# Cross-attention and quantised FFN: two constant fills moved off VectorE, and the context loads issued from another engine at another place

### What does this kernel compute?

```python
def reference(x, ctx_512, w_gate, w_up, w_down):
    x = x + xattn(layernorm(x), ctx_512, ctx_512)   # 32 query heads, 8 kv heads, D=16
    x = x + ffn(layernorm(x), w_gate, w_up, w_down)
    return x

def xattn(q, k, v):
    scores = einsum('bkgsd,bktd->bkgst', qh, kh) / 4
    return einsum('bkgst,bktd->bkgsd', softmax(scores), vh)

def ffn(x, w_gate, w_up, w_down):
    gate, up = mx_linear(x, w_gate), mx_linear(x, w_up)   # both operands quantised
    return mx_linear(silu(gate) * up, w_down)
```

### What does the change do?

The zeros of `va` are filled by GpSimd behind its identity matrices instead of by VectorE. The ones of the three `kT` buffers are written by the Scalar engine (scale 0, bias 1, from any finite input) behind its first three weight loads instead of by VectorE. The context of batch 0 is issued by SyncE behind the first load of x, as it was. The context of batch b+1 is issued by the Scalar engine, right behind the last term of the last query group of batch b, and no longer by SyncE in its step order.

```diff
 sync:
     sp.dma_start(xr[:, 0], x[0]...).then_inc(x_loaded[0], 16)
+    sp.dma_start(qc[:, :, E:QW], ctx[0]...).then_inc(ctx_loaded, 16)
     for s in range(FIRST, LAST):
-        b = early(s, LAG_STATS)
-        if b is not None:
-            if b >= 1:
-                sp.wait_ge(q_transposed, 3 * b)
-                sp.wait_ge(va_set, NC * b)
-            sp.dma_start(qc[:, :, E:QW], ctx[b]...).then_inc(ctx_loaded, 16)
 gpsimd:
+    gp.memset(va[:, :, :, :, :], 0.0).then_inc(va_zero, 1)
     pool.wait_ge(va_zero, 1)
 scalar, q_term:
+                if term == 2 and last == QW // P and b + 1 < B:
+                    act.wait_ge(q_transposed, 3 * (b + 1))
+                    act.wait_ge(va_set, NC * (b + 1))
+                    act.dma_start(qc[:, :, E:QW], ctx[b + 1]...).then_inc(ctx_loaded, 16)
 scalar, behind the first load_weights:
+            act.wait_ge(id_one, 1)
+            for i in range(3):
+                sc.activation(kT[i][KROWS:MROWS, :, :].rearrange("p h s -> p (h s)"),
+                              ident[KROWS:MROWS, 0:1].broadcast_to([MROWS - KROWS, KV * S]),
+                              ACT.Copy, scale=0.0, bias=1.0).then_inc(k_ones, 1)
 vector:
-            ve.memset(va[:, :, :, :, :], 0.0).then_inc(va_zero, 1)
-            for i in range(3):
-                ve.memset(kT[i][KROWS:MROWS, :, :], 1.0).then_inc(k_ones, 1)
```

More of the change, by code:

```diff
@@ L330, in _ @@
             sp.dma_start(xr[:, 0], x[0].rearrange("(c p) e -> p c e", p=P)).then_inc(x_loaded[0], 16)
+            sp.dma_start(qc[:, :, E:QW], ctx[0].rearrange("(c p) e -> p c e", p=P)).then_inc(ctx_loaded, 16)
             for s in range(FIRST, LAST):
-                b = early(s, LAG_STATS)
-                if b is not None:
-                    if b >= 1:
-                        sp.wait_ge(q_transposed, 3 * b)
-                        sp.wait_ge(va_set, NC * b)
-                    sp.dma_start(qc[:, :, E:QW], ctx[b].rearrange("(c p) e -> p c e", p=P)).then_inc(ctx_loaded, 16)
                 b = early(s, LAG_STATS + 1)
@@ L505, in q_term @@
                               ACT.Copy).then_inc((q_one, q_two, abank_read)[term], 1)
+                if term == 2 and last == QW // P and b + 1 < B:
+                    act.wait_ge(q_transposed, 3 * (b + 1))
+                    act.wait_ge(va_set, NC * (b + 1))
+                    act.dma_start(qc[:, :, E:QW], ctx[b + 1].rearrange("(c p) e -> p c e", p=P)).then_inc(ctx_loaded, 16)
             def attended(s):
```

### What did one profiled run look like?

The page is one execution under the profiler, slowest core; times in us unless marked ns, Lnnn a source line. Parts: engine busy times, 40 slices in busy tenths (PEclk is TensorE's granted clock), DMA queues, the critical chain, the costliest instruction groups (busy, mean ns, idle before and its releaser), DMA issues.

```text
span 610.6 us, 10415 instructions
## 1 busy us (share of the span) xinstructions
PE 469.8 (77%) x3293; PEld 238.8 (39%) x3344; DVE 523.3 (86%) x1020; ACT 352.4 (58%) x641; POOL 322.1 (53%) x364
## 2 busy tenths in 40 slices
PE   0414556467777789998999999899999989987785
PEld 0212333223333345454544545454444544442231
DVE  8995999999857589989989997999999887787763
ACT  1653444258757747765865686566565677643221
POOL 3784665565523055436545653654555466566643
PEclk9999999998889989999999999999999999998877
DMA  5397698821915925295263509226250000000000
GB/s 193 125 189 168 151 168 186 199 75 35 144 32 67 94 60 89 30 132 74 42 77 91 75 14 148 50 24 64 39 67 18 2 23 18 2 19 18 17 18 18
DMA packets 61878, 46.68 MB, mean 76 GB/s; under 512 B 3712, under 2 KB 52608, under 8 KB 61824
## 3 DMA queue, kind: packets, MB, share of 16 engines
q1 hardware_dynamic: 55168, 33.04, 35.2%
q10 hardware_dynamic: 6656, 12.98, 7.1%
HBM read 33.55 MB, written 12.06 MB: 75 GB/s over the span
## 4 chain that ended last, share of the span: by engine, by line
PE 39%; DVE 21%; issue 13%; POOL 9%; ACT 8%; DMA 4%; ACTq 2%; SPq 2%; POOLq 0%; DVEq 0%; another core or an unknown queue 0%
PE abank L871 7%; DVE nm L630 6%; PE wabs L927 6%; PE scores L803 5%; PE scores L821 5%; PE gate_ps L885 5%; PE up_ps L894 5%; DVE wmax L606 3%; DVE ffn L684 3%; POOL ffn L411 2%; ACTq L523 2%; ACT pt L493 2%; ACT qTs L504 2%; DVE ffn L676 2%; POOL ffn L452 2%
## 5 line engine op out<-in xcount | busy, mean ns | idle before, releaser
L630 DVE TENSOR_REDUCE nm<-scores 128x2 f32<-128x512 f32 x256 | 172.5, 681 | 32.7 <-PE scores L803 31.7
L493 ACT ACTIVATE pt<-scores 128x512 f32<-128x512 f32 x256 | 150.5, 595 | 40.2 <-PE scores L821 35.6
L411 POOL TENSOR_TENSOR ffn<-ffn,u_inv 128x512 fp8e4<-128x512 f32 x64 | 67.2, 1049 | 137.0 <-DVE u_inv L616 137.0
L803 PE MATMUL scores<-kT,qT 96*128 96x256 bf16 x512 | 109.7, 304 | 31.9 <-ACT pt L493 24.7
L821 PE MATMUL scores<-qT,kT 99*128 99x512 bf16 x256 | 101.7, 397 | 3.6 <-DVE nm L630 2.2
L803 PEld LDWEIGHTS scores<-kT,qT 96*128 96x128 bf16 x512 | 50.5, 107 | 79.3 <-ACT pt L493 40.0
L452 POOL TENSOR_TENSOR ffn<-ffn,u_exp 128x512 bf16<-128x512 fp8e4 x64 | 67.0, 1048 | 26.7 <-DVE ffn L741 24.3
L420 POOL TENSOR_TENSOR ffn<-ffn,wscale 128x1024 bf16<-128x1024 bf16 x24 | 45.7, 1902 | 58.0 <-DVE ffn L690 58.0
L927 PE MATMUL wabs<-wT,ffn 128*128 128x512 bf16 x239 | 65.9, 391 | 11.5 <-ACT ffn L552 8.0
L871 PE MATMUL abank<-pt,va 128*32 128x256 f32 x1024 | 71.5, 398 | 1.5 <-ACT qTs L504 1.0
L894 PE MATMUL up_ps<-wT,ffn 128*128 128x512 bf16 x243 | 65.2, 388 | 4.5 <-DVE ffn L750 3.8
(11 more groups left out here) (80 smaller groups left out, 730.0 us busy)
## 6 DMA issues: line engine op xcount, KB each, us to landing
qT<-q_scratch SPq DMA_DIRECT2D x96, 128.0 KB, 5.6
q_scratch<-qTs SPq DMA_DIRECT2D x8, 960.0 KB, 9.0
xr<-in_x SPq DMA_DIRECT2D x8, 512.0 KB, 8.1
out<-xr SPq DMA_DIRECT2D x16, 256.0 KB, 2.1
xr<-in_L_ffn_w_gate ACTq DMA_DIRECT2D x6, 512.0 KB, 4.4
kT<-q_scratch SPq DMA_DIRECT2D x48, 64.0 KB, 6.3
xr<-in_L_ffn_w_up ACTq DMA_DIRECT2D x5, 512.0 KB, 6.7
xr<-in_L_ffn_w_down ACTq DMA_DIRECT2D x5, 512.0 KB, 5.6
```

The source lines that it names most:

```text
L411: gp.tensor_tensor(blocks(u8), blocks(u[v % 2]), spread(u_inv[:, :]), ALU.mult, saturate=False).then_inc(u8_done, 1)
L493: sc.activation(pt[g % 2][:, tc, hp * 512:hp * 512 + 512], s_bank["exp", 4 * g + n][:, :], ACT.Exp, scale=float(D) ** -0.5).then_inc(exp_d ...
L630: ve.tensor_reduce(nm[:, b % 2, c, h:h + 2], scores, AX.X, ALU.max, negate=True).then_inc(max_done, 1)
L803: last = te.matmul(s_bank["max", 4 * g + n][:, j * S:j * S + S], qT[b % 2][0:KROWS, G * kv + 2 * hp + j, c * P:c * P + P], kT[b % 3][0:KRO ...
```

### How fast was the old version?

| what | value |
|---|---|
| time, median of 3 | 610.93 us (609.81 to 611.48) |
| profiled execution: time, span | 612.38 us, 610.6 us |
| busy share of the span | PE 77%, DVE 86%, ACT 58%, POOL 53% |
| DVE busy in 0 to 55 us | 44.59 of 55.00 us |
| DVE busy in 55 to 100 us, DMA share there | 43.14 of 45.00 us, 0.85 |
| ACT copy-like operation, 128x512 f32, 128x1024 f32 | 597 ns, 1027 ns |
| ACT's table load at the start | 2.29 us, takes 1.28 us |
| issue of a context load, x8, min/median/max | 368/424/7052 ns |

### What was predicted before the run?

It took VectorE's fills to bound the start and batch 1's late context the second stretch; 2.0 + 5.1 = 7.1 us, less 0.3 us for DMA traffic, gave 604.1 us, between 600.5 and 608.0.

### Faster or slower?

Change in run time: -1.2%.

The kernel after takes 604.18 us (median; 600.07 to 605.06) where the kernel before takes 610.37 us beside it: ratio 0.988, 95% interval 0.9838 to 0.9922, so 1.2% faster. Its profiled execution took 603.94 us with a span of 601.8 us.

What follows compares the result with a forecast made beforehand.

Steps and rivals of the forecast that it cites:

- a sum of 7.1 us less 0.3: Whole forecast: 2.0 us from the fills plus 5.1 us from the context, 0.3 us lost to DMA traffic.
- The fills, counted as 2.0 us: Start: without its fills VectorE takes the first weight maximum near 7.2 instead of 9.54 us; at most 2.3, counted 2.0.
- The price of the fills: Start: ones cost the Scalar engine about 1.9 us each, hidden before its weight work near 11 us; GpSimd's fill hides too.
- The context, counted as 5.1 us: Batch 1's context, issued near 31 us, lands early; the weight chunk's absolute values move from 53.10 to 47.95 us.
- the 0.3 us that the prediction let go to the DMA traffic: Deduction from the 7.1 us sum, because DMA traffic moves earlier with everything else.
- The way to the other side: Scalar engine's issue blocks like one of SyncE's (7.05 us) while feeding TensorE, leaving about 612 us; slower given 0.05.
- Passed on to the end: Behind the second stretch VectorE is busy 43.14 of 45.00 us, so an earlier start reaches the end, not absorbed.

### Why was the prediction right?

The time was right, and so was the cause: two waits at the start, the fills in front of the first weight chunk and the late context of batch 1, were taken out, and what they were worth reached the end. The first scores, TensorE's first products of keys and queries, stood at 57.36 us before; they came 3.5 us earlier with the fills moved alone, 3.7 and 4.2 us in two traces with the context moved alone, and 7.1 to 7.2 us with both: in the traces the parts add. The times agree with this only in part. The fills alone took the kernel from 610.6 to 608.19 us (ratio 0.9935), both together from 610.74 to 603.18 us (0.9882). The context alone had 0.9942 over twelve executions, with which the parts add, and 0.9896 over five on another chip, with which they do not. The prediction had a sum of 7.1 us less 0.3. Two terms of that sum were mis-sized, the fills about 1.6 us too low and the context 0.9 to 1.5 us too high; that the errors cancelled is luck.

- **The fills, counted as 2.0 us, were worth 3.6.** The prediction let VectorE start when the first chunk lands, and took that as 7.2 us, from the median landing of 6.5 us over the first two chunks; for the first load alone the same view of before gives 5.3 us. The first of them landed 5.18 us after its issue, so the first weight maximum stands at 5.93 instead of 9.54 us. The median over the two is still 6.3 us after the change: two loads of 512 KB that are under way together do not land together, and the chain waits for the first alone.
- **The price of the fills was right.** The prediction had 1.9 us for each fill of ones on the Scalar engine and said that they hide. They took 1888 ns each at the median and ended at 9.09 us, 0.61 us before that engine had anything else to do. That is little room: with the fills moved alone, where the first chunk landed 0.3 us sooner, it was 0.30 us. The zeros took GpSimd 1.81 us where VectorE had taken 1.76. All four fills of VectorE have records of 1.76 us, for 128 x 2048 fp32 as for 3 x 2048 bf16, and cost it more than that: the three of ones started at 3.47, 5.61 and 7.75 us, 2.14 us apart. The Trainium skill, "VectorE: DVE Perf Modes", section "Zero memsets can be issued as uint32 (trn2)", says that a memset takes one cycle per element whatever the type; on the type the trace agrees, with 1.76 us for 2048 elements of either. Neither the narrow type nor the few partitions made the fills of ones cheap.
- **The context, counted as 5.1 us, brought 5.1 us to the weights and 3.6 to 4.2 us to the first scores.** The prediction took the next bound of the weight chunk (GpSimd's product, ready at 47.95 us) for the next bound of the whole. With the context moved alone that chunk stood at 47.98 us, as computed. But the first scores need the key and query rows read back from the scratch as well, and with the context gone TensorE waited for those: 1.34 us in the kernel after, on key rows that landed 11.84 us after their last issue. Before, the last key rows landed near 52.5 us, about 0.2 us ahead of the context, whose wait hid them. The step that failed is the silent one, that no second transfer stood close behind the first: the 0.3 us that the prediction let go to the DMA traffic were to cover what cost 0.9 to 1.5 us. Holding back the 512 KB load of x beside the read-backs moved the first scores up by another 1.1 us, 0.9 of it by the key rows' landing, and the kernel took 602.27 us; the rest of the 11 us was not taken apart.
- **What made the context late was its place behind the store and its read-backs.** With the fills moved and the context issued by SyncE at the new moment, ahead of the store of the queries, the weight chunk stood at 44.40 us, as in the kernel after, and the first scores 6.27 us earlier than before; 3.5 of these are the fills', so the place brought 2.7 of the context's 3.6 us there. The kernel took 605.93 us. Issuing from the Scalar engine adds the other 0.9 us in the traces, where the store goes out and lands sooner; in the times this is not told apart. The Trainium skill, "DMA: Bandwidth & Descriptors", section "Issuing engines are not separate DMA queues", says that transfers issued on several engines run on the same 16 DMA engines, and that a second issuing engine saves only issue time: the context landed in 2.1 us from SyncE and in 2.2 us from the Scalar engine, which agrees; in the old place it took 9.14 us. For the store behind it the second issuer saved more than issue time: with both on SyncE the store went out 0.44 us later and then took 6.8 instead of 5.5 us to land, and no run takes that apart.
- **The way to the other side did not come.** The prediction feared an issue that blocks the Scalar engine as one of SyncE's had blocked for 7.05 us. The seven issues on the Scalar engine took 375 to 390 ns each.
- **"Passed on to the end" holds within what a single execution can show.** The prediction argued that VectorE, busy 43.14 of 45.00 us behind the start, passes an earlier start on. Over the runs the gain by the ratio follows the lead at the first scores: 4.0 us for a lead of 3.5 (fills alone), 3.5 for 4.2 (context alone, twelve executions), 6.5 for 6.3 (context by SyncE), 7.3 for 7.15 (the kernel after), 8.9 for 8.2 (with the load of x held back as well). The exception is the context alone over five executions, 6.3 us for 3.7. The leads in the traces drift by up to 1.6 us through the attention stage (7.2 us at batch 0, 5.6 us at batch 7 in the kernel after; 3.6 and 4.2 us with the fills alone) and jump in the last 50 us, where the granted clock was 0.83 in the trace of before and 0.93 in that of after. So the 8.8 us between the two spans are not the change's worth; 7.2 to 7.3 us by the two ratios (0.9882 and 0.988), or 6.2 to 7.6 us by the medians, are. What the lead loses or gains on the way in each trace was not taken apart by an experiment.

### What carries over to other kernels?

When a wait is taken out, list everything else that the waiting operation needs, with its landing time: the gain ends at the second latest, and a transfer that landed just in time before is the first candidate. A median landing over several loads is not the landing of the first one; take it from the chain of waits, or give the term a range that reaches down to it. A load that does not depend on the work in front of it in its issuer's order should be issued when its buffer comes free. Here that place was worth more than the engine that issues it, 2.7 against 0.9 us at the first scores, but a transfer set ahead of others on one engine can delay those (here the read-backs by 1.70 us).

### What did the runs show of the hardware?

Twelve read-backs of 128 and 64 KB, over rows of 512 bytes, issued in 5.8 us by the kernel after, had the last of them land 11.84 us after its issue. Between 39 and 50 us, while the later ones were under way beside loads of 512 KB, the DMA engines moved 168 GB/s; between 4 and 9 us, with loads of x, context and weights alone, 386 GB/s. The windows of after (columns as above) give a DMA share of over 1 for both stretches, so a full DMA share does not tell how much is moved:

```profile
39.00:50.00 11.00, 3.91 (x22) 2.60 (x22) 8.29 (x14) 7.08 (x12) 8.98 (x7) 1.00 1.20 168
4.00:9.00 5.00, 0.00 (x0) 0.00 (x0) 3.00 (x9) 5.00 (x3) 1.48 (x3) 1.00 1.05 386
```

Single executions of one kernel on this one core spread by 3 to 8 us (603.63 to 611.09 us for one of them), so two kernels, the context moved alone over five executions and both parts over four on another chip, could look alike at 604.15 and 604.18 us while their traces stood 3.45 us apart at the first scores. The trace at a fixed early operation resolved this better than the times did.
